# Three of a half's five transpose groups go to the gram's PSUM banks, and the fourth table is loaded earlier

### Which function is being tuned?

```python
e = jnp.stack([tbl_0[ids[:, 0]], tbl_1[ids[:, 1]],
...
               tbl_26[ids[:, 26]]], axis=1)            # (2048, 27, 128)
interactions = jnp.einsum('bfd,bgd->bfg', e, e)
x = interactions.reshape(B, F * F)[:, TRIL_IDX]         # (2048, 351)
z = jnp.concatenate([r_bottom_mlp_out, x], axis=1)
h = jnp.concatenate([z, r_bottom_mlp_out], axis=1)      # 128 + 351 + 128 = 607
h = jnp.maximum(h @ W_top1 + b_top1, 0.0)               # 512
h = jnp.maximum(h @ W_top2 + b_top2, 0.0)               # 256
y = h @ W_top3                                          # 1
```

### What was edited?

Groups 0, 1 and 2 of each half are now transposed into `gram_bank` 0, 1 and 2, with semaphores of their own (`early_full`, `early_copied`), and they leave the list `FILLS`; groups 3 and 4 and the few extra groups stay in `col_bank`. Such a group waits until the gram of the half before has been copied out of its bank, and the gram of its own half now waits for the copies of all groups. ScalarE copies groups 0 and 2, VectorE copies group 1 (ScalarE in the first half). In the order of the loads on SyncE's queue, the fourth table and the identity now come ahead of the second lookup's ids.

```diff
--- before.py
+++ after.py
@@ -132,11 +132,14 @@
 assert FRONT == 3 and NG == 5
 FILLS = []
 for what in FRONT_ORDER:
-    FILLS += lookup_fills(what[1]) if what[0] == "lookup" else [what]
+    if what[0] == "lookup":
+        FILLS += lookup_fills(what[1])
+    elif what[2] >= BANKS:
+        FILLS += [what]
 FRONT_FILLS = len(FILLS)
 for h in range(HALVES):
     if h > 0:
-        FILLS += [("transpose", h, g) for g in groups_of(h)]
+        FILLS += [("transpose", h, g) for g in groups_of(h) if g >= BANKS]
     if h < LAST:
         for n in AFTER[h]:
             FILLS += lookup_fills(n)
@@ -223,6 +226,8 @@
         masks_used = sem("masks_used")
         col_full = [sem(f"col_full{b}") for b in range(BANKS)]
         col_copied = [sem(f"col_copied{b}") for b in range(BANKS)]
+        early_full = [sem(f"early_full{g}") for g in range(BANKS)]
+        early_copied = [sem(f"early_copied{g}") for g in range(BANKS)]
         hot_copied = sem("hot_copied")
         gram_full = [sem(f"gram_full{b}") for b in range(BANKS)]
         gram_copied = [sem(f"gram_copied{b}") for b in range(BANKS)]
@@ -281,16 +286,41 @@
             n = h * NG + g
             return 16 * sum(GROUPS[k % NG][1] for k in range(n % RING, n + 1, RING))
 
+        def transposed_signal(h, g):
+
+            if g < BANKS:
+                return early_full[g], h + 1
+            n = transpose_fill(h, g)
+            return col_full[n % BANKS], n // BANKS + 1
+
+        def transposed_copied(h, g):
+
+            if g < BANKS:
+                return early_copied[g], h + 1
+            n = transpose_fill(h, g)
+            return col_copied[n % BANKS], n // BANKS + 1
+
+        def transpose_bank(h, g):
+
+            if g < BANKS:
+                return gram_bank[g].rearrange("p q g -> p (q g)")
+            return col_bank[transpose_fill(h, g) % BANKS]
+
+        def copied_by_scalar(h, g):
+
+            if g < BANKS:
+                return h == 0 or g != 1
+            return on_scalar(transpose_fill(h, g))
+
         def transposed(h, g):
 
-            n = transpose_fill(h, g)
             if g >= NG:
                 ks = EXTRA[h][g - NG]
                 step = ks[1] - ks[0] if len(ks) == 2 else 1
                 return eT[:, :, ks[0]:ks[-1] + 1:step], \
-                    col_bank[n % BANKS][:, 0:len(ks) * HALF].rearrange("p (f s) -> p s f", s=HALF)
+                    transpose_bank(h, g)[:, 0:len(ks) * HALF].rearrange("p (f s) -> p s f", s=HALF)
             return eT[:, :, HOT + GROUPS[g][0]:HOT + GROUPS[g][0] + GROUPS[g][1]], \
-                col_bank[n % BANKS][:, 0:GROUPS[g][1] * HALF].rearrange("p (f s) -> p s f", s=HALF)
+                transpose_bank(h, g)[:, 0:GROUPS[g][1] * HALF].rearrange("p (f s) -> p s f", s=HALF)
 
         def looked_up(n, k):
 
@@ -346,8 +376,7 @@
                     before = h * NG + g - RING
                     if before >= 0:
 
-                        n = transpose_fill(before // NG, before % NG)
-                        pool.wait_ge(col_full[n % BANKS], n // BANKS + 1)
+                        pool.wait_ge(*transposed_signal(before // NG, before % NG))
                     if h >= 2 and g == 0:
 
                         last = (h - 1) * SETS - 1
@@ -430,9 +459,9 @@
             load_hot_ids(0)
             sp.dma_start(idx[:, first_ids:], idx_d[:, first_ids:]).then_inc(idx_loaded, 16)
             load_table(SPLITS[2])
+            load_table(SPLITS[3])
+            sp.dma_start(ident[:, :], ident_d).then_inc(ident_loaded, 16)
             load_hot_ids(1)
-            sp.dma_start(ident[:, :], ident_d).then_inc(ident_loaded, 16)
-            load_table(SPLITS[3])
             for i in range(4, HOT):
 
                 if i != 8:
@@ -491,12 +520,11 @@
                         nc.scalar.activation(out, src, ACT.Copy).then_inc(col_copied[fill % BANKS], 1)
 
             def copy_transposed(h, g):
-                fill = transpose_fill(h, g)
-                if on_scalar(fill):
-
-                    act.wait_ge(col_full[fill % BANKS], fill // BANKS + 1)
+                if copied_by_scalar(h, g):
+
+                    act.wait_ge(*transposed_signal(h, g))
                     out, src = transposed(h, g)
-                    nc.scalar.activation(out, src, ACT.Copy).then_inc(col_copied[fill % BANKS], 1)
+                    nc.scalar.activation(out, src, ACT.Copy).then_inc(transposed_copied(h, g)[0], 1)
 
             def place_hot(h, m):
 
@@ -693,12 +721,11 @@
                         nc.vector.tensor_copy(out, src).then_inc(col_copied[fill % BANKS], 1)
 
             def copy_transposed(h, g):
-                fill = transpose_fill(h, g)
-                if not on_scalar(fill):
-
-                    dve.wait_ge(col_full[fill % BANKS], fill // BANKS + 1)
+                if not copied_by_scalar(h, g):
+
+                    dve.wait_ge(*transposed_signal(h, g))
                     out, src = transposed(h, g)
-                    nc.vector.tensor_copy(out, src).then_inc(col_copied[fill % BANKS], 1)
+                    nc.vector.tensor_copy(out, src).then_inc(transposed_copied(h, g)[0], 1)
 
             def copy_pairs(h):
                 if h > 0:
@@ -804,16 +830,19 @@
                 else:
                     pe.wait_ge(gathered[(h * NG + g) % RING], gathered_count(h, g))
                     sources = [rows_of(h, g)[:, i * D:(i + 1) * D] for i in range(GROUPS[g][1])]
-                fill_free(fill)
+                if g >= BANKS:
+                    fill_free(transpose_fill(h, g))
+                elif h > 0:
+
+                    pe.wait_ge(gram_copied[g], STRIPS * used(h * SETS, g))
                 for i, src in enumerate(sources):
-                    last = nc.tensor.transpose(col_bank[fill % BANKS][:, i * HALF:(i + 1) * HALF], src, ident[:, :])
-                last.then_inc(col_full[fill % BANKS], 1)
+                    last = nc.tensor.transpose(transpose_bank(h, g)[:, i * HALF:(i + 1) * HALF], src, ident[:, :])
+                last.then_inc(transposed_signal(h, g)[0], 1)
 
             def multiply_pairs(h):
 
-                for g in groups_of(h)[-3:]:
-                    fill = transpose_fill(h, g)
-                    pe.wait_ge(col_copied[fill % BANKS], fill // BANKS + 1)
+                for g in groups_of(h):
+                    pe.wait_ge(*transposed_copied(h, g))
                 pe.wait_ge(hot_copied, h + 1)
                 for s in range(SETS):
                     n = h * SETS + s
@@ -856,6 +885,8 @@
             def last_layer1_bottom():
 
                 pe.wait_ge(gram_copied[1], STRIPS * used(HALVES * SETS, 1))
+                for b in range(BANKS):
+                    pe.wait_ge(col_copied[b], used(len(FILLS), b))
                 pe.wait_ge(bottom_loaded[(TILES - 1) % 2], 16 * ((TILES - 1) // 2 + 1))
                 for m in range(N1 // 128):
                     nc.tensor.matmul(layer1_out(TILES, m), w1[:, X_CHUNKS, m * 128:(m + 1) * 128],
```

### What does the profiler show before the change?

One profiled execution on the slowest core, in us unless ns is written; L12 is line 12 of the kernel. 1 busy time (PEld: TensorE's weight loads), 2 busy tenths in 40 slices (PEclk: granted clock), 3 DMA queues, 4 the chain that ended last, 5 costly groups with the idle time before them and its releaser, 6 DMA issues.

```text
span 390.1 us, 9144 instructions
## 1 busy us (share of the span) xinstructions
PE 351.6 (90%) x3637; PEld 299.1 (77%) x3637; DVE 268.5 (69%) x386; ACT 167.7 (43%) x371; POOL 273.0 (70%) x284
## 2 busy tenths in 40 slices
PE   0678986878999999999999999999999999996976
PEld 0666865756888888888888888888888988795876
DVE  1899695578777897879696997879695867541200
ACT  3346732305462714527262606335363536273223
POOL 4777877777777777777777777777777777776010
PEclk9999996989999999999999999999999999999889
DMA  7996344942333243352423243342423342322000
GB/s 204 261 265 158 93 115 109 249 150 83 96 86 91 66 133 84 78 170 60 124 62 96 54 138 82 113 133 68 104 70 75 74 111 55 102 61 66 2 20 2
DMA packets 20738, 40.56 MB, mean 104 GB/s; under 512 B 7256, under 2 KB 11428, under 8 KB 20696
## 3 DMA queue, kind: packets, MB, share of 16 engines
q1 hardware_dynamic: 11376, 21.17, 20.3%
q0 software_dynamic: 8960, 18.22, 18.1%
q10 hardware_dynamic: 360, 0.59, 0.5%
HBM read 36.86 MB, written 0.01 MB: 95 GB/s over the span
## 4 chain that ended last, share of the span: by engine, by line
PE 66%; POOL 9%; DMA 6%; DVE 5%; issue 4%; SPq 3%; ACT 3%; DVEq 2%; ACTq 1%; POOLq 0%
PE col_bank L789 28%; PE gram_bank L826 13%; POOL rows L367 9%; PE mlp_bank L849 8%; PE col_bank L809 6%; PE mlp_bank L882 6%; PE mlp_bank L845 3%; DMA rows<-in_tbl,idx 3%; DVEq L683 2%; DVE mask L677 2%; DMA hot_i<-in_hot_ids 2%; SPq L417 2%; DVE mask L680 2%; ACT pairs L536 1%; DMA idx<-in_gather_ids 1%
## 5 line engine op out<-in xcount | busy, mean ns | idle before, releaser
L367 POOL DMA_INDIRECT rows<-in_tbl,idx x272 | 265.2, 975 | 86.1 <-issue 76.2
L789 PE MATMUL col_bank<-mask,parts 125*128 125x512 f32 (+3 forms) x736 | 163.5, 380 | 17.3 <-DVE mask L677 13.0
L789 PEld LDWEIGHTS col_bank<-mask,parts 125*128 125x128 f32 x736 | 131.3, 195 | 43.7 <-DVE parts L717 11.5
L677 DVE TENSOR_SCALAR mask<-hot_i,rowid 125x1029 fp32r<-125x1029 int32 (+6 forms) x144 | 152.4, 1058 | 13.1 <-PE col_bank L789 2.4
L536 ACT ACTIVATE pairs<-gram_bank 26x208 f32<-26x208 f32 x162 | 56.6, 349 | 29.5 <-PE gram_bank L826 21.6
L505 ACT ACTIVATE eT<-eH 128x256 f32<-128x256 f32 (+1 forms) x62 | 42.0, 783 | 55.1 <-DVE eH L693 54.9
L826 PEld LDWEIGHTS gram_bank<-eT 128*58 128x58 f32 x2048 | 59.1, 137 | 7.2 <-issue 6.5
L826 PE MATMUL gram_bank<-eT 128*58 128x52 f32 x2048 | 61.7, 221 | 1.4 <-ACT eT L499 0.8
L701 DVE COPY eT<-col_bank 128x384 f32<-128x384 f32 (+1 forms) x35 | 21.7, 622 | 45.9 <-PE col_bank L809 45.6
L809 PE MATMUL col_bank<-ident,rows 128*128 128x128 f32 x272 | 38.3, 276 | 11.5 <-DMA rows<-in_tbl,idx 6.9
L711 DVE COPY pairs<-gram_bank 26x208 f32<-26x208 f32 x94 | 34.3, 365 | 20.4 <-PE gram_bank L826 17.1
(11 more groups left out here) (39 smaller groups left out, 76.5 us busy)
## 6 DMA issues: line engine op xcount, KB each, us to landing
hot_i<-in_hot_ids SPq DMA_DIRECT2D x11, 516.0 KB
rows<-in_tbl,idx POOLq DMA_INDIRECT x272
pairs<-in_tbl SPq DMA_DIRECT2D x5, 448.0 KB
hot_i<-in_hot_ids SPq DMA_DIRECT2D x7, 256.0 KB
hot_i<-in_hot_ids SPq DMA_DIRECT2D x2, 512.0 KB
bottom<-in_bottom SPq DMA_DIRECT2D x8, 128.0 KB, 4.1
x<-in_tbl SPq DMA_DIRECT2D x2, 448.0 KB
x<-pairs SPq DMA_DIRECT2D x16, 39.0 KB
```

The lines of the kernel that those rows point to most:

```text
L367: pool.indirect_dma_start(out=rows_of(h, g)[:, i * D:(i + 1) * D], out_offset=None, in_=tables[GATHERED_TABLES[f]], in_offset=bass.Indirec ...
L677: last = nc.vector.tensor_scalar(mask_of(0), ids, row_of(ks[0], c), None, ALU.is_equal)
L789: last = nc.tensor.matmul(col_bank[fill % BANKS][:, 0:size], parts[k][0:ROWS, part, c * D:(c + 1) * D], mask[0:ROWS, entry % MASKS, at:at ...
```

### What were the times without the change?

| what | value |
|---|---|
| median of 3 executions | 388.95 us (388.46 to 389.52) |
| the profiled execution's own time | 392.26 us |
| its span | 390.1 us |
| TensorE matmul busy | 351.6 us (90%) |
| GpSimd busy | 273.0 us (70%) |
| of it the gathers into `rows` | 272, 265.2 us, 975 ns each |
| VectorE busy | 268.5 us (69%) |
| ScalarE busy | 167.7 us (43%) |

### What was expected?

GpSimd's gathers were taken to bound the kernel: 358.3 us of gathers + 2.6 us for the last rows + 29.2 us of tail = 390.1 us of span, unchanged. The predicted time was 388.6 us, between 386.9 and 390.1.

### Faster or slower?

The kernel now needs 0.66% more time.

The kernel after takes 392.2 us (median of 42 executions) where the kernel before, timed beside it, takes 390.13 us (42 executions). The ratio is 1.0066, 95% interval 1.0047 to 1.0084: slower, by some 2.6 us. The ratio leaves out the executions that lie over 1.5% above the fastest of their kernel (two of them took 500.47 and 687.81 us), so it is not the quotient of the two medians, which differ by 2.1 us. The other times of either kernel spread over some 7 us, so single traces have to be read with care: the profiled execution of after took 393.31 us, that of before 392.26 us, which is 3.3 us above the median of three given ahead of the prediction.

What follows compares the result with a forecast made beforehand.

Steps and rivals of the forecast that it cites:

- GpSimd bounds the kernel and is never held up: Whole gather stream: gathers run back to back to 358.32 us, with no wait after the first over 0.3 us.
- The earlier second lookup is swallowed by the wait for rows: Front: second lookup 1 to 2 us earlier, swallowed by TensorE's 2.14 us wait for gathered rows at 28.88 us.
- Later gains end as a longer idle ahead of the last group, and the tail keeps its length: End: TensorE's later gains become an idle longer than 3.29 us before the last group; the tail's length is unchanged.
- The sum: Whole span: 358.3 us of gathers, 2.6 us for the last rows and 29.2 us of tail give 390.1 us, unchanged.
- the tail's 29.2 us: Serial work from the last group's transposes at 360.92 us to the span's end at 390.1 us, length kept.
- Stretched gathers, some 2 us: Front: reordered loads and earlier VectorE work stretch more gathers, adding some 2 us, giving 391 us; chance of slower 0.21.

### Why was the prediction wrong?

The forecast was no change, 388.6 us with a range of 386.9 to 390.1 us; the measured time was 392.2 us against 390.13 us, a ratio of 1.0066 (1.0047 to 1.0084).

**The main cause.** The change brings TensorE early to a wait that it cannot shorten, and behind that wait its clock is lower and the serial work takes longer. The further PSUM banks do make TensorE faster: the seven halves from 2 to 9 take 144.32 us instead of 146.80 us. But GpSimd's gathers set when the rows of the last group (the last three tables of the last 128 samples) arrive, so TensorE idles ahead of that group: 2.79, 3.21 and 3.12 us in three traces of kernels with the new banks. Up to the idle the granted clock is 1.00, in the 6 us behind it 0.67 to 0.72 on average, and the 16 matmuls of layer 2, which lie ahead of the last half's dot products on the path to the end, take 5.31, 4.75 and 6.18 us instead of 3.62 us. With 24 useless transposes put into that idle, the clock stayed at 1.00, layer 2 took 3.62 us, and the kernel fell from 1.0079 (1.0047 to 1.0111) to 0.9994 (0.9965 to 1.0024) of before: the whole loss, within these intervals. The transposes act only in the last 32 us, so it is there that the loss arises or is made good. The new banks without the new load order were also slower than before, 1.0040 (1.0009 to 1.0071). The Trainium skill, "TensorE: Matmul & The Clock Gate", Part 1, says the same of the mechanism: an engine that has idled is let through at half its 2.4 GHz until it has been busy again. The trace agrees with it, by the window's 0.72 and by layer 2.

**"GpSimd bounds the kernel and is never held up": right.** After the change, too, no wait between gathers is over 0.3 us, and the gathers run in one stream to 359.26 us. What the prediction did not have is how thin the lead is: when VectorE's 512-wide masks were made slower (7.40 instead of 4.97 us for ten), GpSimd had to wait for TensorE up to 2.3 us at a time, and the kernel went to 396.4 us.

**"The earlier second lookup is swallowed by the wait for rows": right, but the wait had the same price.** ScalarE took up the fourth table 2.1 us earlier and TensorE waited 3.35 instead of 2.14 us for the rows of the fourth group. Behind that wait the granted clock was 0.75 from 30 to 40 us, where before has 1.00, and the next lookup took 9.85 us instead of 7.68 us.

**"Later gains end as a longer idle ahead of the last group, and the tail keeps its length": the step that failed.** The idle ahead of the last group was not longer than the 3.29 us of before (2.79, 3.21 and 3.12 us); a part of the gain ended in waits of about 1 us for rows in the last three halves. And the tail has no fixed length: behind the idle layer 2 took 4.75 to 6.18 us instead of 3.62 us, and the filler in the idle took the loss away. The row that shows the price was at hand: in the kernel before, too, layer 2 took 5.31 us behind the idle of 3.29 us, and 3.62 us the six times that it ran earlier. The sum took the tail's 29.2 us as fixed, so it could not come out slower by TensorE becoming faster.

**The profiled execution taken for a typical one: the second miss.** The trace of before was of an execution of 392.26 us, where the three timed ones took 388.46 to 389.52 us. It had the idle and the slow layer 2, so the 29.2 us already held that price, while the forecast of 388.6 us lies by the median of the three, 388.95 us. That median was low as well: over 42 executions the kernel before has 390.13 us, which is the top of the stated range, so 1.2 of the 3.6 us between forecast and measurement have nothing to do with the change. Other executions of the old banks had no idle: with only the load order changed, TensorE came late, did layer 2 in 3.62 us, and the span was 388.0 us. So the change did not add an idle to a kernel that had none. That it made usual what before was one of the cases is the reading that fits; how often before idles was not counted, since a trace shows one execution. The mean granted clock of each execution gives a hint: its median is 0.971 over 12 executions of after and 0.980 over 12 with the filler; the 29 of before beside them have 0.978. The step from 0.980 to 0.971, over 390 us, is an estimated 3.5 us of work at the full clock. The mean covers the front too, and the trace of before has 0.978 with the slow layer 2 in it, so it does not count the idles.

**"Stretched gathers, some 2 us": named as the way to slower; how much of it is there stays open.** In the traces of before and after the last gather is issued 0.94 us later. It started at 357.65 to 358.61 us in three traces with the old load order, and at 358.92 to 360.29 us in four with the new one (a fifth, with slower masks, is left out, as TensorE held its gathers up). But the first 50 gathers do not set the two orders clearly apart: what they took above 0.94 us each adds up to 6.7 to 8.0 us in the three and 7.6 to 9.4 us in the four. The load order alone took 1.0031 of before (0.9996 to 1.0065), so whether it costs time is open. The slow third lookup goes with the idle ahead of it: with the old order it took 7.68 us behind 0.24 us and 8.98 us behind 2.94 us, with the new one 7.68 us behind 2.38 us and 9.85 us behind 3.35 us. It was slow in four of the five traces with the new order and in one of the three with the old one, too few to lay it to the order.

### What carries over to other kernels?

When one engine's stream sets the end, making another engine faster only moves its wait, and on TensorE a wait just ahead of a serial tail was not free (here 16 matmuls took up to 6.18 us instead of 3.62 us): look at the granted clock and at the same matmuls' times on both sides of it. Before a gain is booked as "swallowed by an idle", price the work behind the idle at the lower clock. Compare the profiled execution's own time with the median: if it lies well above (here by 0.85%), its tail need not be the usual one.

### What did the runs show of the hardware?

A gather that falls on certain VectorE instructions takes GpSimd longer: 0.97 to 1.16 us instead of 0.94 us on the 512-wide masks, and 2.10 us where it began 0.20 us into a subtraction of 1.48 us with two SBUF inputs of 125x1280. With the same masks made from gapped ids VectorE needed 0.74 instead of 0.50 us for one, and the gathers beside them took 0.94 to 0.95 us. The Trainium skill, "SBUF — State Buffer", "Who interferes with whom", says that VectorE and GpSimd share one pair of SBUF ports, which VectorE takes in its two-port modes (both pairs at once), and that a VectorE instruction with two SBUF inputs gets its second input through the pair's read side; the traces agree, by these numbers. For this kernel the faster mask was worth more than the undisturbed gathers: the gapped form cost some 0.6% over after (1.014 against 1.0079 of before, in two sets of runs).
